# Attention logits computed from unsplit f32 queries and keys in 32-row tiles of the TensorE array

## The diff under test

Queries and keys stay in plain f32 (`qT`, `kT`), with 16 live rows for each head. A logit product takes those 16 rows alone, in the head's own 32-row tile of the array. The text logits of a pair of heads go to two banks, one for each head, with both texts beside each other in a bank, and the products of the two heads alternate; the image logits of a pair share one bank, the two images in different column halves. All the splitting steps, the zeroing of `qa`, `qh`, `ka`, `kb` and the copies per head are gone. The order of the units on the engines is written anew by pairs of heads, and in layer 1 ScalarE copies back the image tile of each pair (one of three units, three of six before).

```diff
-        qa = sb("qa", [128, GROUPS * ZW + ZOVER], F32R)
-        qh = sb("qh", [128, GROUPS * ZW + ZOVER], F32R)
-        qm = sb("qm", [128, GROUPS * ZW + ZOVER], F32R)
-        key_parts = sb("key_parts", [128, max(2 * HEADS * T2, UNITS * 2 * D)], F32R)
+        kT = sb("kT", [128, GROUPS, T2])
...
 # tokenizer, VectorE
-            for t in (qa, qh):
-                for g in range(GROUPS):
-                    nc.vector.tensor_copy(t[:, ZW * g + T:ZW * g + ZP], kf[:, 0:ZP - T])
-            for o in range(0, HEADS * T2, ZERO_RUN):
-                ins = nc.vector.tensor_copy(ka[:, o:o + ZERO_RUN], kf[:, 0:ZERO_RUN])
...
 # ScalarE, text keys (three instructions for the text queries become one likewise)
-                nc.scalar.activation(k_up[:, g, :].rearrange("p (b j) -> p b j", b=BC), of_texts(bank), ACT.Identity,
-                                     bias=head_col(H_BK_UP, g), scale=head_col(H_UP, g))
-                act_keys(0, g, of_texts(bank), texts, range(GH)).then_inc(kt_ready, 1)
+                nc.scalar.activation(of_group(kT, g)[:, :, 0:NTXT], of_texts(bank), ACT.Identity, bias=head_col(H_BK, g)).then_inc(kt_ready, 1)
...
 # TensorE, logits
-            for q, k in ((qa, ka), (qh, kb)):
-                for b, o in still:
-                    keys = k[:, 2 * T2 * pair:2 * T2 * pair + 2 * T2].rearrange("p (j t) -> p j t", j=2)[:, :, T * b:T * b + T]
-                    ins = nc.tensor.matmul(by_head(bank), q[:, ZW * g + o:ZW * g + o + 128], keys, start=(q is qa and b == still[0][0]),
-                                           stop=(s == 1 and q is qh), skip_group_check=True)
+        def head_rows(pair, j):
+            at = HW * ((2 * pair + j) % GH)
+            return 2 * pair // GH, slice(at, at + HD)
+
+        def pe_text_logits(pe, s, pair):
...
+            for b in range(BC):
+                for cell in (TEXT_FIRST, TEXT_SECOND):
+                    g, r = head_rows(pair, cell)
+                    ins = nc.tensor.matmul(by_two(bank_of(s, pair, cell))[:, b, :], qT[r, g, T * b:T * b + NTXT], kT[r, g, T * b:T * b + T],
+                                           start=(b == 0), stop=(s == 1), skip_group_check=True)
...
+        def pe_image_logits(pe, s, pair, j):
...
+            for b in range(BC):
+                ins = nc.tensor.matmul(PS[64 * b:64 * b + 64, bank_of(s, pair, IMAGE_CELL), T * j:T * j + T],
+                                       qT[r, g, T * b + NTXT:T * b + NTXT + 64], kT[r, g, T * b:T * b + T],
+                                       start=(j == 0), stop=(s == 1), skip_group_check=True)
...
 # ScalarE, keys of the front of a layer
-                nc.scalar.activation(of(kh, g), p, ACT.Identity, bias=0.0 if s else head_col(H_BK, g),
-                                     scale=head_col(H_GAMMA, g) if s else 1.0).then_inc(kh_ready, 1)
-                act_keys(s, g, p, of, ACT_HEADS).then_inc(ka_ready, 1)
+                if s:
+                    ins = nc.scalar.activation(kT[:, g, :], PS[:, K_BANKS[s][g], 0:T2], ACT.Identity, scale=head_col(H_GAMMA, g))
+                else:
+                    ins = nc.scalar.activation(of_group(kT, g)[:, :, NTXT:T], of_images(K_BANKS[s][g]), ACT.Identity, bias=head_col(H_BK, g))
+                ins.then_inc(k_ready, 1)
...
 # VectorE, front and middle of a layer
-                for out, c in ((qh, H_UP), (qm, H_LOW)):
-                    ins = nc.vector.tensor_scalar(of(out, g), of(qT, g), head_col(c, g), None, ALU.mult)
-                ch.link(ins)
-                low_queries(nc.vector, g, of).then_inc(qa_ready, 1)
-            def high_and_low_keys(g):
-                dve.wait_ge(kh_ready, GROUPS * s + g + 1)
-                copies(g, ka, kh, DVE_HEADS)
...
```

More of the change, by code:

```diff
@@ L112 @@
 PRING = 6
[L114 to L117 removed]
+CELLS_A_PAIR = 3
+ACT_TURNED_TILE = 2
 AFTER_TOKENIZER = 15
@@ L555, in pe_queries @@
             for k in range(2):
-                for at, o, n in ((0, 0, T), (ZP, T + NTXT, NB), (ZP + NB, T, NTXT)):
-                    ins = nc.tensor.matmul(PS[:, Q_BANKS[1][g], at:at + n], w_qk[:, 2, k, g, :], part(xT[0:HC], k)[:, o:o + n],
-                                           start=(k == 0 and o == 0), stop=(k == 1), skip_group_check=True)
+                ins = nc.tensor.matmul(PS[:, Q_BANKS[1][g], 0:T2], w_qk[:, 2, k, g, :], part(xT[0:HC], k), start=(k == 0), stop=(k == 1))
             ins.then_inc(q_psum, 1)
@@ L602, in pe_front_second, with by_two @@
                 pe_keys(g)
-        def pair_and_tile(u):
-            return divmod(u, TILES)
-        def by_head(bank):
+        def by_two(bank):
             return PS[:, bank, 0:T2].rearrange("p (j t) -> p j t", j=2)
[L612 to L619, removed]
-            if s == 0:
[L621 to L630, removed]
-            for q, k in ((qa, ka), (qh, kb)):
-                for b, o in still:
-                    keys = k[:, 2 * T2 * pair:2 * T2 * pair + 2 * T2].rearrange("p (j t) -> p j t", j=2)[:, :, T * b:T * b + T]
-                    ins = nc.tensor.matmul(by_head(bank), q[:, ZW * g + o:ZW * g + o + 128], keys, start=(q is qa and b == still[0][0]),
-                                           stop=(s == 1 and q is qh), skip_group_check=True)
[L636 to L641, removed]
@@ new lines, in cell_bank, with cell_count, bank_of, pe_wait_bank @@
+        def cell_bank(s, k):
+            return L_BANKS[s][k % len(L_BANKS[s])]
+        def cell_count(pair, k):
+            return CELLS_A_PAIR * pair + k + 1
+        TEXT_FIRST, TEXT_SECOND, IMAGE_CELL = range(CELLS_A_PAIR)
+        BANK_OF_CELL = {TEXT_FIRST: 0, TEXT_SECOND: 1, IMAGE_CELL: 2}
+        def bank_of(s, pair, cell):
+            return cell_bank(s, CELLS_A_PAIR * pair + BANK_OF_CELL[cell])
+        def pe_wait_bank(pe, s, pair, cell):
+            flight, place = len(L_BANKS[s]), CELLS_A_PAIR * pair + BANK_OF_CELL[cell]
+            if place >= flight:
+                before, slot = divmod(place - flight, CELLS_A_PAIR)
+                last = next(c for c, at in BANK_OF_CELL.items() if at == slot)
+                pe.wait_ge(p_ready, NL * s + cell_count(before, last))
+                return
+            bank = bank_of(s, pair, cell)
+            if bank in Q_BANKS[s]:
+                pe.wait_ge(q_ready, GROUPS * s + Q_BANKS[s].index(bank) + 1)
+            if bank in K_BANKS[s]:
+                pe.wait_ge(k_ready, GROUPS * s + K_BANKS[s].index(bank) + 1)
@@ new lines, in pe_wait_queries @@
+        def pe_wait_queries(pe, s, pair):
+            g = 2 * pair // GH
+            pe.wait_ge(q_ready, GROUPS * s + g + 1)
+            pe.wait_ge(k_ready, GROUPS * s + g + 1)
+        def head_rows(pair, j):
+            at = HW * ((2 * pair + j) % GH)
+            return 2 * pair // GH, slice(at, at + HD)
+        def pe_text_logits(pe, s, pair):
+            pe_wait_queries(pe, s, pair)
+            for cell in (TEXT_FIRST, TEXT_SECOND):
+                pe_wait_bank(pe, s, pair, cell)
+            for b in range(BC):
+                for cell in (TEXT_FIRST, TEXT_SECOND):
+                    g, r = head_rows(pair, cell)
+                    ins = nc.tensor.matmul(by_two(bank_of(s, pair, cell))[:, b, :], qT[r, g, T * b:T * b + NTXT], kT[r, g, T * b:T * b + T],
+                                           start=(b == 0), stop=(s == 1), skip_group_check=True)
+                    if s and b == BC - 1:
+                        ins.then_inc(l_psum, 1)
+            if s == 0:
+                for cell in (TEXT_FIRST, TEXT_SECOND):
+                    pe_mask(cell, bank_of(s, pair, cell)).then_inc(l_psum, 1)
@@ new lines, in pe_image_logits @@
+        def pe_image_logits(pe, s, pair, j):
+            pe_wait_queries(pe, s, pair)
+            if j:
+                pe.wait_ge(image_psum, PAIRS * s + pair + 1)
+            else:
+                pe_wait_bank(pe, s, pair, IMAGE_CELL)
+            g, r = head_rows(pair, j)
+            for b in range(BC):
+                ins = nc.tensor.matmul(PS[64 * b:64 * b + 64, bank_of(s, pair, IMAGE_CELL), T * j:T * j + T],
+                                       qT[r, g, T * b + NTXT:T * b + NTXT + 64], kT[r, g, T * b:T * b + T],
+                                       start=(j == 0), stop=(s == 1), skip_group_check=True)
+            if j == 0:
+                ins.then_inc(image_psum, 1)
+            else:
+                if s == 0:
+                    ins = pe_mask(IMAGE_CELL, bank_of(s, pair, IMAGE_CELL))
+                ins.then_inc(l_psum, 1)
@@ L643, in tile_rows, with pe_mask, turned_by_act @@
+        def pe_mask(cell, bank):
+            own, m = ((NTXT, T), mask_img) if cell == IMAGE_CELL else ((0, NTXT), mask_txt)
+            return nc.tensor.matmul(by_two(bank)[:, :, own[0]:own[1]], ident_bf[:], m[:].unsqueeze(1).to_broadcast([128, 2, own[1] - own[0]]),
+                                    start=False, stop=True, skip_group_check=True)
         def tile_rows(u):
             return IROWS if u % TILES == IMAGES else NTXT
```

(178 more changed lines are left out.)

162 lines of the change are left out of this document (39 added, 123 removed).

## The program it belongs to

```python
h = tokenizer(x)                      # 16 x 50 tokens of width 192: two patch branches, 5 depthwise convolutions
h = concatenate([h, txt], axis=1)     # 178 tokens: 50 of the image (T = 178), 128 of the text
# layer 1 of attention, 12 heads of width 16
attn = einsum('bihd,bjhd->bhij', q, k) * scale[None, :, None, None]
attn = where(mask, -inf, attn)        # the diagonal, but for token 0
h = h + (softmax(attn) @ v) @ w_proj + b_proj
# layer 2: logits q @ k^T * 16**-0.5, z-scored over the keys, gamma * z, softmax, @ v
x = layernorm(h + attn2)
h = layernorm(x + ff(x))              # 4 experts, the two best are combined
```

## The kernel as it stood

| | before |
|---|---|
| time, median of 3 runs | 221.59 us (221.39 to 222.62) |
| the profiled execution's own time | 222.16 us |
| its span on the slowest core (core 4) | 220.4 us |
| span of the other cores | 216.7 to 217.9 us |
| mean granted clock, by core | 0.920 to 0.949 |
| busy: PE, PEld | 183.8 us (83%), 144.9 us (66%) |
| busy: DVE, ACT, POOL | 138.6, 123.2, 103.1 us |
| chain that ended last | PE 58%, DVE 25%, ACT 9%, issue 3%, DMA 3% |

### One profiled run, no edit

How to read it: one execution, slowest core, us unless ns; L and a number is a source line. 1 busy time by engine, 2 the same in 40 slices (tenths; PEclk the granted TensorE clock), 3 DMA queues, 4 the chain that set the end, 5 groups by cost and what they waited for, 6 DMA issues and landing times.

```text
span 220.4 us, 3769 instructions; the slowest of 8 cores (216.7 to 220.4 us)
## 1 busy us (share of the span) xinstructions
PE 183.8 (83%) x1283; PEld 144.9 (66%) x1283; DVE 138.6 (63%) x353; ACT 123.2 (56%) x341; POOL 103.1 (47%) x185
## 2 busy tenths in 40 slices
PE   0499199998676799999988699879979999999990
PEld 0499199883554577545976485434439988889980
DVE  0249945563489956445579969872687753447655
ACT  2185048767656467441499969971026576465611
POOL 5089921563889873800025544694599910000000
PEclk9999769999969679999999769997997999999996
DMA  5999980000000004065000000000000000000001
GB/s 122 256 249 255 262 353 7 3 1 1 3 0 0 0 10 136 0 207 224 1 4 0 0 0 3 0 1 3 1 0 4 0 0 0 0 3 0 0 0 50
DMA packets 3100, 11.91 MB, mean 54 GB/s; under 512 B 451, under 2 KB 1418, under 8 KB 2826
## 3 DMA queue, kind: packets, MB, share of 16 engines
q1 hardware_dynamic: 2496, 11.33, 17.3%
q10 hardware_dynamic: 586, 0.36, 0.7%
HBM read 11.41 MB, written 0.27 MB: 53 GB/s over the span
## 4 chain that ended last, share of the span: by engine, by line
PE 58%; DVE 25%; ACT 9%; issue 3%; DMA 3%; SPq 0%; DVEq 0%
PE PS L820 9%; PE PS L797 8%; PE PS L721 5%; PE PS L675 5%; PE PS L634 5%; PE PS L425 3%; DMA haar<-in_haar 3%; PE PS L737 3%; DVE key_parts L1245 3%; PE PS L395 2%; DVE key_parts L1125 2%; ACT probs L1013 2%; PE PS L496 2%; PE PS L432 2%; DVE mx L1261 2%
## 5 line engine op out<-in xcount | busy, mean ns | idle before, releaser
L1268 POOL TENSOR_TENSOR zfactor<-zfactor,half_power 128x2 f32<-128x2 f32 x18 | 13.2, 732 | 32.5 <-ACT turned L1038 32.3
L675 PE MATMUL PS<-early,probs 128*128 128x128 f32 (+1 forms) x108 | 20.7, 308 | 8.4 <-ACT probs L1013 3.6
L1328 DVE TENSOR_TENSOR qh<-hid,qa 128x370 fp32r<-128x370 f32 x24 | 14.4, 605 | 18.2 <-ACT hid L1091 14.6
L1088 ACT ACTIVATE qa<-PS,late 128x370 fp32r<-128x370 f32 x24 | 13.7, 571 | 20.4 <-PE PS L820 20.4
L675 PEld LDWEIGHTS PS<-early,probs 128*128 128x128 f32 (+1 forms) x108 | 13.7, 159 | 14.7 <-issue 11.7
L1261 DVE TENSOR_REDUCE mx<-PS 128x2 f32<-128x356 f32 x36 | 18.6, 522 | 5.8 <-PE PS L639 4.9
L634 PE MATMUL PS<-key_parts,qa 128*128 128x356 f32 x48 | 19.2, 444 | 3.2 <-DVE key_parts L1245 2.9
L797 PE MATMUL PS<-qa,key_parts 128*128 128x370 f32 x72 | 20.3, 336 | 0.1
L1023 DVE COPY turned<-PS 128x384 f32<-128x384 f32 (+1 forms) x27 | 14.4, 538 | 6.6 <-PE PS L675 6.5
L1013 ACT ACTIVATE probs<-PS,zbias,zfactor 128x178 f32<-128x178 f32 x36 | 16.8, 562 | 2.0 <-DVE zbias L1277 2.0
L1013 ACT ACTIVATE probs<-PS,mx 128x178 f32<-128x178 f32 x36 | 12.5, 412 | 8.8 <-DVE mx L1261 8.8
(11 more groups left out here) (241 smaller groups left out, 507.7 us busy)
## 6 DMA issues: line engine op xcount, KB each, us to landing
w<-in_w SPq DMA_DIRECT2D x1, 2304.0 KB, 10.9
w<-in_w SPq DMA_DIRECT2D x1, 1536.0 KB, 21.6
w<-in_w_rest SPq DMA_DIRECT2D x2, 768.0 KB, 13.6
w_qk<-in_w_qk SPq DMA_DIRECT2D x2, 576.0 KB, 16.3
rows<-in_rows SPq DMA_DIRECT2D x1, 768.0 KB, 17.0
w_pw<-in_w_pw SPq DMA_DIRECT2D x1, 720.0 KB, 16.3
pl_cols<-in_pl_cols SPq DMA_DIRECT2D x1, 576.0 KB, 9.8
pg_cols<-in_pg_cols SPq DMA_DIRECT2D x1, 576.0 KB, 12.0
```

The lines of the kernel that those rows point to most:

```text
L675: ins = nc.tensor.transpose(PS[:, bank, 128 * c:128 * c + n], probs[0:n, u % PRING].rearrange("p j t -> p (j t)")[:, 128 * c:128 * c + 128 ...
L1088: nc.scalar.activation(hid_hi[u % 3], PS[:, H_BANKS[u % 3], 0:XN], ACT.Relu, bias=b1[:, u:u + 1])
L1328: nc.vector.tensor_tensor(hid_lo[u % 3], hid[u % 2][:], hid_hi[u % 3], ALU.subtract).then_inc(lo_ready, 1)
```

## Measured

The kernel now needs 5.7% more time.

| | before | after |
|---|---|---|
| time, median (6 runs each) | 221.73 us (221.04 to 222.62) | 234.42 us (234.10 to 237.94) |
| ratio | | 1.057, 95% interval 1.053 to 1.060 |
| profiled execution: its time, span of the slowest core | 222.16, 220.4 us | 237.94, 236.1 us |
| mean granted clock, by core | 0.920 to 0.949 | 0.796 to 0.838 |
| busy: PE, PEld | 183.8, 144.9 us | 213.4, 149.0 us |

The profiled execution is a slower one than most; in the others, at 234.1 to 234.9 us, the cores' clocks lie between 0.80 and 0.84 too.

The account below looks back on a forecast made before the run. The prediction held that the splitting sits on the chain in four places while the logits hardly pay. Gains of 5 + 2 + 2 + 4 + 2 + 5 less 2 make 18, so 221.6 - 18 = 203.6 us; predicted 203.5, within 197 to 211.

Parts of the forecast that it names:

- the logits cost 2 us over 12 pairs: TensorE's logits in both attention loops: 1.5 us a pair of heads instead of 1.36, costing 2 us, partly in ScalarE's shadow.
- The gain ahead of the first logits: Before layer 1's loop: 5 us from the tokenizer's zeroing, 2 from the text keys, 2 from TensorE's wait for key parts.
- The front of layer 2: Start of layer 2: the same front as in layer 1, where TensorE waits for key parts, was worth 2 us.
- 4 us in layer 1 and 5 us in layer 2: Middle of both loops: parts no longer made on VectorE (layer 1) or on ScalarE and VectorE (layer 2) save these times.
- ScalarE becomes the limit of layer 2: Layer 2 loop: ScalarE's 0.60 + 0.82 us for 18 units is 25.6 us, plus other evictions, against the loop's 36.
- Two heads side by side: TensorE's logits: 16 f32 instructions a pair, 2.44 us one at a time, were estimated at 1.5 us with two side by side.
- The way named to the other side, 224 us: Loops: non-overlapping 32-row tiles cost 13 us, order by pairs 8, shortened front only half real; slower had chance 0.04.

## Looking back

### Why the prediction was wrong

The forecast was 203.5 us, from 221.6 minus 18; the kernel took 234.4 us.

**Main cause: the clock.** The logit products that take 16 of the array's 128 rows bring the granted clock down to 0.50, 1.2 GHz, in nearly all of both attention loops, although TensorE is busy 94% of the time there (9.55 of 10 us in a window of layer 1). With nothing changed but the rows that each logit product takes, 128 instead of 16, the kernel took 216.4 us, 2.7% less than before and 18 us less than the changed kernel, at a clock of 0.96 to 0.99 instead of about 0.82, and that with text logits that were dearer (1.23 us a pair of heads instead of 0.80). With only the image logits taking all rows it took 217.1 us. Both of these kernels add up the logits of four heads, so they show where the time went and are no kernels to use. The step in which the sums stay right, from 16 rows to 32 of which 16 hold zeros, brought 4 us (230.4 us). How much of the 18 us goes by the rows that a product names, and how much by the values that are live in them, is therefore open. The Trainium skill, in "TensorE: Matmul & The Clock Gate", section "HAM oscillation — how this bites in real kernels", puts a falling clock down to gaps in which TensorE waits. Here the traces disagree: with TensorE busy 9.55 of 10 us the clock stood at 0.50, and with it busy 7.89 of 10 us, in the kernel with all rows, at 1.00; the measurement decides.

**The step that failed: "the logits cost 2 us over 12 pairs" was priced at the wrong clock.** The estimate was 1.5 us a pair of heads, against 1.36 before. At full clock the trace shows 0.80 + 2 x 0.45 = 1.7 us, which would make 4 us over 12 pairs, not 2. But the loops ran at half of it, at 1.49 + 2 x 0.78 = 3.05 us, which would make about 20. And the clock took everything else in the loops along: three transposes 0.83 us against 0.48, sixteen value instructions 1.50 us against 0.88. All prices in the sum were taken at the clock of the kernel before, as if a change in the form of the products left it alone. The two loops were to get shorter by some 7 us after this cost; they grew from 35.1 to 48.6 us and from 40.5 to 55.4 us.

**The gain ahead of the first logits was right.** Forecast were 5 us in the tokenizer, because the zeroing of the key parts went, 2 us from the text keys and 2 us from the wait for key parts at the front of layer 1. The first logits began 11.5 us earlier, at 50.67 instead of 62.16 us, with 9 forecast; VectorE began the depthwise convolution at 15.36 instead of 22.93 us. This is why the kernels that kept their clock came in under the kernel before at all. The front of layer 2, with 2 us forecast, was worth 1.1 us.

**"4 us in layer 1 and 5 us in layer 2", from parts that no longer have to be made in the middle of the loops, failed too.** These gains were to show as soon as the clock was up. With all logits at 128 rows the loop of layer 1 ran at 1.00 and took 34.7 us, against 35.1 us at a mean of 0.85 before; with the image logits alone at 128 rows it took 32.8 us. The loop of layer 2 grew with the clock up, too. In the kernel with all rows it took 48.4 us on the slowest core, at a mean clock of 0.86, and 44.5 us on a core that had 1.00 all through, against 40.5 us at 0.87 before. So, going by these two cores, about 4 of its 8 us of growth are the clock again, and 4 us are something else. On the core with the full clock TensorE was busy 35.2 of the 44.5 us, against 34.3 of 40.5 before: it had 0.9 us more work and 3 us more idle time. On both cores the chain of waits in layer 2 runs in a ring between engines; this is the slowest core's (short waits of up to 0.08 us are left out between these lines; L1222 is the maxima, L1053 the squares, L1228 and L1229 the root, L1235 and L1236 the factor and the offset, L1031 the exponentials, L700 the transposes, L1041 the copy back):

```profile
106.83 0.45 DVE mx L1222
107.31 0.71 ACT turned L1053 x4
108.02 0.79 ACT probs L1031 x2
108.81 0.14 issue
108.95 0.53 PE PS L700 x3
109.51 0.56 DVE turned L1041
110.06 0.45 DVE mx L1222
110.53 0.72 ACT turned L1053 x4
111.33 0.70 POOL zfactor L1228
112.10 0.20 POOL zfactor L1229
112.33 0.18 DVE zfactor L1235
112.53 0.16 DVE zbias L1236
```

That points to the new order by pairs, in which a transpose waits for exponentials only just made; no run here changed the order alone, so this is argued and not shown. Whatever its cause, the longer loop of layer 2 accounts for most of what lay between the 216 us of the kernels with a high clock and the 203.5 us forecast.

**"ScalarE becomes the limit of layer 2" did not come true.** It was busy 24.2 of the 40 us from 120 to 160 us, and TensorE, at half clock, 38.4.

**"Two heads side by side" as the reason for a cheap text logit was wrong in its mechanism.** With the two heads' products one after the other, not alternating, the eight instructions took 0.81 us all the same, and the kernel 237.0 us, no different from the changed one within the intervals. Eight 64-row instructions took 1.40 us, eight 128-row ones 1.23. Why those of 16 rows take 0.80 us stays open.

**The way named to the other side, 224 us, was not the way taken.** It had the tiles not overlapping and the order by pairs giving time back. A pair's text logits stayed at 0.80 us at full clock, so the first did not happen; and the clock, which cost the most, was not among its reasons.

What stays open: whether the text products alone, at 128 rows, would do as much as the image products alone did (that was not tried), and whether a filler in larger amounts, or of other values, would pay. With two bf16 products of the identity by 384 columns before the transposes of each unit (a tile of rows for a pair of heads) the kernel took 247.9 us, and only some cores got their clock back in layer 1.

### What to carry to other kernels

Price a change on TensorE at both clock levels, and ask what it does to the clock before adding up its gains: a product that takes few rows of the array can save work everywhere else and still halve the pace of the whole loop. Where narrow products are wanted, look whether they can name more rows for nothing. Here 32 rows, 16 of them zeros, cost the text logits nothing (0.81 us with either at full clock) and gave 4 us with the right sums. Four image instructions took 0.45 us with 16 rows and with 128; zeros in the other heads' rows of one operand would keep the sums of that form right, but this was not tried on the changed kernel. The kernel before had such zeros in its keys, in fp32r, and its clock too fell, to 0.66 in one window of layer 1 with TensorE busy 7.10 of 10 us, so it is no sure cure. And when an engine is relieved, check first that its work, and not a ring of waits through several engines, set the pace: 23 us less on ScalarE and 25 us less on VectorE over the whole kernel shortened no loop by more than 2.3 us even at full clock.

### What the runs showed of the hardware that was not expected

- Busy time of TensorE does not predict its clock: 9.55 of 10 us busy at 0.50 with 16-row products, 7.89 of 10 us busy at 1.00 with 128-row ones.
- Rows that hold only zeros help the clock: naming 32 rows instead of 16, the 16 more all zeros, took 4 us off, 234.4 to 230.4 us, with the mean clock at 0.83 to 0.87 instead of 0.80 to 0.84.
- Cores of one execution can part over the clock and stay apart in time: with two whole-array products added before the transposes of each unit, core 4 regained 1.00 in layer 1 and ended at 230.3 us, core 2 did not and ended at 245.8 us. With all logits at 128 rows core 5 kept 1.00 through layer 2 and ended at 206.8 us, core 1 did not and ended at 214.9 us.
- Two mask products behind row-tiled text logits took 0.32 us, behind whole-array ones 0.22 us. The Trainium skill, in "TensorEngine Tiling (Array Packing)", section "Key Properties", says that a change of tiling mode drains TensorE; the traces agree in direction, with 0.10 us here, though no run shows that the drain is what the 0.10 us are.
